# The kept-keys attention stage: GpSimd takes the roots of a sequence's rows one sequence later

**Trace summary.** The page is one execution under the profiler, slowest core; times in us unless marked ns, Lnnn a source line. Parts: engine busy times, 40 slices in busy tenths (PEclk is TensorE's granted clock), DMA queues, the critical chain, the costliest instruction groups (busy, mean ns, idle before and its releaser), DMA issues. The chain is left out here.

```text
span 1244.1 us, 23877 instructions
## 1 busy us (share of the span) xinstructions
PE 1071.4 (86%) x8787; PEld 554.0 (45%) x8787; DVE 930.2 (75%) x2038; ACT 746.3 (60%) x1218; POOL 568.9 (46%) x689
## 2 busy tenths in 40 slices
PE   7939877777966999999998689998886999999998
PEld 4426444444444444444443244444443444444443
DVE  7587766666576788887787488888884787787775
ACT  3654544444513666666665388888884666666664
POOL 6641234444143676666665101122201766666664
PEclk9857877788667999999999599999998999999999
DMA  7000000000005544566641000000004555666652
GB/s 230 2 0 2 2 2 2 2 1 2 1 1 120 120 103 104 108 136 139 136 102 38 1 2 2 2 2 1 2 2 100 119 108 117 128 144 146 145 118 47
DMA packets 46116, 78.94 MB, mean 63 GB/s; under 512 B 4553, under 2 KB 11409, under 8 KB 45617
## 3 DMA queue, kind: packets, MB, share of 16 engines
q1 hardware_dynamic: 46000, 77.41, 29.1%
HBM read 74.26 MB, written 3.15 MB: 62 GB/s over the span
## 5 line engine op out<-in xcount | busy, mean ns | idle before, releaser
L1914 POOL TENSOR_TENSOR stacks<-hid,hid_hi 128x512 f16<-128x512 f32 x256 | 295.5, 1159 | 209.2 <-ACT hid_hi L1830 209.2
L1840 ACT ACTIVATE PS<-PS,m_bg 128x512 f32<-128x512 f32 x256 | 169.0, 660 | 162.2 <-PE PS L1768 161.8
L1871 DVE TENSOR_TENSOR probs<-PS,w_wide 128x512 f32<-128x512 f32 x256 | 176.0, 687 | 92.8 <-ACT PS L1840 91.7
L1876 DVE SCALAR_TENSOR_TENSOR hid<-PS,m_bu,probs 128x512 f32<-128x512 f32 x256 | 192.3, 751 | 9.0
L1612 DVE TENSOR_REDUCE mz<-PS 128x2 f16<-128x512 f32 x256 | 165.3, 691 | 34.1 <-PE PS L1363 31.4
L1830 ACT CAST hid_hi<-hid 128x512 f16<-128x512 f32 (+1 forms) x272 | 165.8, 610 | 26.5 <-DVE hid L1876 25.9
L321 POOL TENSOR_TENSOR var_eps<-moments,epsilon 128x2 f32<-128x2 f32 (+1 forms) x88 | 17.7, 201 | 357.6 <-DVE moments L1647 191.0
L1543 ACT ACTIVATE probs<-PS 128x1024 f32<-128x1024 f32 x128 | 131.5, 1027 | 26.1 <-PE PS L1355 25.6
L1766 PE MATMUL PS<-x_hi,wg_hi 128*128 128x512 f16 x272 | 104.0, 383 | 15.1 <-PEq L515 7.3
L1782 PE MATMUL PS<-hid_hi,wd_hi 128*128 128x512 f16 x256 | 97.2, 380 | 8.4 <-POOL stacks L1914 8.4
L1767 PE MATMUL PS<-x_lo,wg_hi 128*128 128x512 f16 x272 | 104.1, 383 | 0.0
(11 more groups left out here) (229 smaller groups left out, 2110.6 us busy)
## 6 DMA issues: line engine op xcount, KB each, us to landing
w_wide<-w_scratch SPq DMA_DIRECT2D x128, 512.0 KB, 12.5
out_dram<-X SPq DMA_DIRECT2D x8, 256.0 KB, 17.8
w_wide<-wg_dram SPq DMA_DIRECT2D x1, 1088.0 KB, 8.0
w_wide<-wu_dram SPq DMA_DIRECT2D x1, 1088.0 KB, 10.2
w_wide<-wd_dram SPq DMA_DIRECT2D x1, 1088.0 KB, 11.4
w_scratch<-wT SPq DMA_DIRECT2D x16, 64.0 KB, 1.6
X<-x_dram SPq DMA_DIRECT2D x1, 768.0 KB, 5.1
sel<-sel_dram SPq DMA_DIRECT2D x1, 512.0 KB, 4.1
```

The source lines that it names most:

```text
L1840: nc.scalar.activation(gate_shared if k == 0 else gate, gate, ACT.Silu, bias=m_bg[0:m, e:e + 1], scale=1.0 / WS).then_inc(s_silu, 1)
L1871: nc.vector.tensor_tensor(gw[:, r, :], PS[:, (cp + k) % 2, :], w_wide[:, cp, k - 1, :], ALU.mult).then_inc(s_gw, 1)
L1876: nc.vector.scalar_tensor_tensor(hid[:, r, :], PS[:, 2 + (cp + k) % 2, :], m_bu[:, e:e + 1], gw[:, r, :], ALU.add, ALU.mult).then_inc(s_hi ...
L1914: nc.gpsimd.tensor_tensor(hid_lo[:, r, :], hid[:, r, :], hid_hi[:, r, :], ALU.subtract).then_inc(s_hlo, 1)
```

**Old kernel.**

- time, median of 3 (lowest to highest): 1242.13 us (1238.86 to 1245.7)
- profiled execution, its own time: 1245.95 us
- its span in the profile: 1244.1 us
- busy: PE / DVE / ACT / POOL: 1071.4 / 930.2 / 746.3 / 568.9 us
- mean granted TensorE clock, share of full: 0.911

**Task.**

```python
# x: 16 sequences x 256 rows x 128 channels
x = x + 0.5 * _L0_ffn_ref(_layernorm(x), ...)
x = x + _L0_attn_ref(_layernorm(x), ...)      # the stage of the change
x = x + 0.5 * _L0_ffn_ref(_layernorm(x), ...)
x = x + 0.5 * _L1_ffn_ref(_layernorm(x), ...)
x = x + _L1_attn_ref(_layernorm(x), ...)
x = x + 0.5 * _L1_ffn_ref(_layernorm(x), ...)
...
def _layernorm(x, eps=1e-05):
    m, v = jnp.mean(x, -1, keepdims=True), jnp.var(x, -1, keepdims=True)
    return (x - m) / jnp.sqrt(v + eps)
...
def _L0_attn_ref(hidden_states, ...):         # 16 heads of 8, 102 of 256 keys kept per head
    ...
    _, top_idx = jax.lax.top_k(rs_t, k_keep)
    keep = keep.at[..., top_idx].set(True)
    sparse = jnp.where(keep[:, :, None, :], attn, NEG_INF)
    w = softmax(sparse)
    out = jnp.einsum('bhqk,bhkd->bhqd', w, v)
```

**Modification.** In the loop over sequences GpSimd takes the roots of sequence b - 1 behind the addition for sequence b, and those of the last sequence behind the loop. Operations, their number and their shapes stay; so does what VectorE does.

```diff
                         nc.gpsimd.tensor_tensor(x2, x2, att[:, b % 2, :, :], ALU.add).then_inc(s_att0, 1)
-                        rstds(pool, b * TPB, TPB, b + st0, b % 2)
+                        if b >= 1:
+                            rstds(pool, (b - 1) * TPB, TPB, b - 1 + st0, (b - 1) % 2)
+                    rstds(pool, (BATCH - 1) * TPB, TPB, BATCH - 1 + st0, (BATCH - 1) % 2)
```

**After the run.** Faster: a run takes 3.7% less time than it did.

| | before | after |
|---|---|---|
| time, median of 4 (lowest to highest) | 1242.07 us (1238.86 to 1245.7) | 1195.46 us (1191.58 to 1199.75) |
| ratio, 95% interval | | 0.9625 (0.958 to 0.967) |
| profiled execution, its span | 1245.95, 1244.1 us | 1193.61, 1191.7 us |
| mean granted TensorE clock | 0.911 | 0.937 |

The change wins 46.6 us.

The account below looks back on a forecast made before the run. A chain through GpSimd (late moments, roots, xn) was taken to bound the kept-keys step; 48.5 + 3.2 + about 1.5 = 53 us, less 2 us, takes 1242 to 1191 us, range 1182 to 1207.

Parts of the forecast that it names:

- the idle time alone: Kept-keys stage, if the clock doesn't stay up: only TensorE's idle time is won, 11 x 3.17 = 35 us, giving 1207 us.
- the new step: Kept-keys step without the wait: 11.7 us at full clock, from transposes at 129.34 to TensorE's end at about 141.0.
- 48.5 us for ten steps: Ten kept-keys steps fall from 16.55 to 11.7 us each, winning 48.5 us.
- The 2 us that it took off: Loss in the kept-keys stage: GpSimd's addition and root, just ahead of VectorE's selection, may hold it up; 2 us.
- The step with the first wait: Kept-keys stage, TensorE's first wait for xn falls away: 3.2 us won.
- the 1.5 us: End of the kept-keys stage: about 1.5 us won from the slow TensorE clock behind the last wait.

**Why the prediction was right.**

**The main cause.** The prediction said that at the end of each step TensorE stands idle for `xn`, the normalised rows of a later sequence, because GpSimd makes them behind roots whose moments come late in the step; that TensorE's clock is low behind each such wait; and that both go with the new order. The traces show this. GpSimd went through its loop in order, and TensorE waited 35.0 us for xn over eleven steps; in the 4.70 us behind ten of these waits it ran at half clock (0.50), behind the other at 0.63. With xn out from behind the roots no such wait is left in the trace, the granted clock of the ten full steps goes from 0.80 to 1.00, the step from 16.55 to 11.90 us, and the kernel from 1242.07 to 1195.46 us, where 1191 us was forecast.

It was tested from two sides. Merely exchanging xn and the roots, with the roots in the same step as before, gives 1192.71 us: that the roots come a sequence late is the means, not the cause. And with the old order, but VectorE's selection of kept keys held back until xn was made, the wait for xn was gone as well (the two passes of xn took 1.57 us in place of 4.96), though the kernel only came to 1214.48 us, since VectorE is then late. The times before agree: the passes began at 139.25 us and TensorE's own work ended at 141.18, so passes of 1.57 us would have been through in time. The wait thus needed both, the late roots and the selection that blocks the second pass.

The Trainium skill, "SBUF — State Buffer", section "Who interferes with whom", says that a VectorE instruction with two SBUF inputs contends with a GpSimd instruction that reads SBUF, and that the second to issue is blocked. The traces agree on xn behind the selection: a pass takes 0.79 us alone and up to 4.2 us beside the selection of 3.55 us. They agree less where GpSimd began first. After the change the root is recorded from 200.51 to 201.23, the selection starts at 200.63 inside it, and still takes 3.55 us; with xn and roots exchanged, a pass of xn began 0.18 us ahead of the selection, which took only 0.13 us more.

**How the 46.6 us split.** With matmuls that nothing reads put into TensorE's old wait, so that the transposes still waited for xn but the clock stayed at 0.98, the kernel took 1220.04 us: 22.0 us, nearly half, came with the clock alone, and the other 24.6 us when the idle time went too. By the step: 16.55 us as it was, 14.07 us in most steps with the clock kept, 11.90 us without the wait, that is 2.48 us by the clock and 2.17 us more; two steps in which the clock was low all the same make the clock's part by the medians the smaller one. The 2.17 us are the wait of 3.17 us less the 0.99 us that TensorE now waits for VectorE. The prediction had the idle time alone at 35 us, for the case that the clock stayed low. That case was not run; with the clock kept, the idle time is worth 24.6 us by the medians, because a third of each wait became a wait for VectorE, which is the bound of the stage now (busy 107.5 of 120.2 us).

The Trainium skill, "TensorE: Matmul & The Clock Gate", section "HAM oscillation — how this bites in real kernels", tells of a kernel whose loop waits in every turn and starts each turn on the slow clock. This kernel is such a case: 0.50 in the 4.70 us behind a wait of 3.17 us.

**The terms of the sum.** The prediction took 11.7 us for the new step, from the one step before the first wait, and so 48.5 us for ten steps; in the traces it is 165.5 - 119.0 = 46.5 us. That one step was 0.2 us short of the steady pace: TensorE waited 0.79 us for VectorE in it and waits 0.99 us in the steady steps. The likely reason, not tried, is that the step ahead of it had no statistics of finished rows to make on VectorE. The 2 us that it took off for a selection held up by the root were wrong in their reason, since the selection follows the work ahead of it on VectorE without a gap and takes as long as before; by luck they stand for the 2 us of this pace. The step with the first wait gave 15.01 - 11.70 = 3.3 us, forecast at 3.2. Behind the last wait 4.1 us were won and not the 1.5 us that were put there without a working: that end of the stage ran at a granted clock of 0.60 for 35.4 us and now runs at 0.82 for 31.3 us, so more than the first microseconds behind the wait were slow. With matmuls put into the waits ahead of it, and all waits left, the same end ran at 0.67 and took 32.6 us, so 2.8 of the 4.1 us came with the clock.

These terms add up to 53.9 us, against about 53 us forecast before the 2 us came off; two errors of 2.0 and 2.6 us in opposite directions cancel in that. From 53.9 us go the 1.05 us by which the steps ahead of the first wait ended later in the execution after the change (transposes at 130.39 us in place of 129.34), which leaves the 52.8 us seen at the gated layer. The medians lie 46.6 us apart and not 51; the executions of one kernel alone differ by 7 to 8 us (1238.86 to 1245.95 us before, 1191.58 to 1199.75 us after), so the remaining 4.4 us say nothing on a term.

**Not settled.** Of the four executions of the kernel after, two with a mean clock of 0.937 are the shorter ones, two with 0.930 the longer. Where in the program those differ is open, as only that of 1193.61 us has a trace. Between the two traces the clock differs also where the change touches nothing: from 82 to 100 us, at the start of the stage, it was 0.65 before and 0.50 after.

**What to carry to other kernels.**

Where an engine goes through its instructions in order, as GpSimd did here, look at what stands behind an instruction that waits: work for a later stage whose inputs have long been there should come first, and what waits for late inputs after it. Price a wait of TensorE by what its clock does behind it as well as by its idle time; putting useless matmuls into the wait tells the two apart. And price what remains by the engine that becomes the bound, from a step in its steady pace rather than the first one without the wait.

**What the runs showed of the hardware.**

Shorter waits than the 3.17 us of the kernel before also brought TensorE's clock down: with VectorE's selection held back until xn was made, TensorE waited 2.25 us for VectorE in nine of ten steps, the clock of the ten steps was 0.86, and a group of eight matmuls behind the wait took 1.08 us in place of 0.64 us. With waits of 0.99 us, after the change, it was 1.00. And matmuls put into the wait to keep TensorE at work did not hold the clock in every step: nine groups of 26 took 3.00 us, two some 4.67 us.
